# The last transposes of attention moved ahead of the value products, with one head normalised on VectorE

## The edit

In the last two rounds TensorE's order becomes: transposes of unit 14, value products of unit 13, low product of the first pair, transposes of unit 15, value products of unit 14, value products of unit 15. The transposes of unit 15 go into banks 0 and 1. Their second head is normalised by VectorE, their first one still by GpSimd. The low product of the first pair is written into banks 2 and 3, where it was in bank 6, so that the first mix product waits for both tanhs of that pair, where it waited for one. On VectorE the inputs of that low product come in the round of unit 14, and the two residual additions of sample 2 come behind the copy of unit 14's transposes.

```diff
@@ -257,6 +257,7 @@
     bq, bv, block = par0("bq", HP, 2), par0("bv"), par0("block")
     SCALE = CC ** -0.5
     HALF = [slice(0, CC), slice(CC, P)]
+    LAST_HEAD = (UNITS - 1, 1)
     HALF_PAIRS = [(h, copy) for h in range(2) for copy in range(2)]
 
     stats = sb("stats", [P, PAIRS, 6])
@@ -294,6 +295,9 @@
 
     def scores(g, h):
         return banks[2 * (g % 2) + h]
+
+    def turned_banks(g):
+        return banks[0:2] if g == UNITS - 1 else turned
 
     def both_scores(g):
         first = shared.psum[:, 4 * (g % 2) * C:4 * (g % 2 + 1) * C]
@@ -339,6 +343,7 @@
     probs_ready = sem("probs_ready")
     recip_ready = sem("recip_ready")
     norm_ready = sem("norm_ready")
+    last_norm_ready = sem("last_norm_ready")
     turned_ready = sem("turned_ready")
     pT_by_act = sem("pT_by_act")
     pT_by_dve = sem("pT_by_dve")
@@ -390,7 +395,8 @@
 
         for g in range(UNITS):
             for h in range(2):
-                normalise(g, h)
+                if (g, h) != LAST_HEAD:
+                    normalise(g, h)
 
             if g == UNITS // 2 + 1:
 
@@ -483,7 +489,15 @@
             if g > 1:
 
                 dve.wait_ge(attended, g - 1)
-            nc.vector.tensor_copy(row_half(g, 1), blocks(turned[1])).then_inc(pT_by_dve, 1)
+            nc.vector.tensor_copy(row_half(g, 1), blocks(turned_banks(g)[1])).then_inc(pT_by_dve, 1)
+
+        def normalise_last_head():
+            g, h = LAST_HEAD
+            dve.wait_ge(recip_ready, 2 * g + h + 1)
+            for q in range(QT):
+                n = 2 * h + q
+                row = probs[:, g % PROBS, h, q, :]
+                nc.vector.tensor_scalar(row, row, recip[:, g % 2, n:n + 1], None, ALU.mult).then_inc(last_norm_ready, 1)
 
         def add_residual(m, part):
 
@@ -514,6 +528,8 @@
         take("qq", 3)
         for g in range(UNITS):
             m, v = divmod(g, HP)
+            if g == UNITS - 1:
+                normalise_last_head()
             if g > 0:
                 take_pT(g - 1)
             if g in IN_SLOT:
@@ -521,9 +537,11 @@
             if g + 2 < UNITS:
                 row_max(g + 2)
             if g + 1 < UNITS:
+                if g == UNITS - 2:
+                    low_inputs(nc, dve, shared, 0)
                 for h in range(2) if g > 0 else (1,):
                     invert_sums(g + 1, h)
-            if m > 0 and v in (1, 2):
+            if 0 < m < B - 1 and v in (1, 2):
                 add_residual(m - 1, v - 1)
             if m == B - 2 and v == 3:
 
@@ -531,8 +549,9 @@
                 norm1.moments(nc, dve, X, 0)
             if m == B - 1 and v == 0:
                 norm1.normalise(nc, dve, X, 0)
+        for part in range(2):
+            add_residual(B - 2, part)
         take_pT(UNITS - 1)
-        low_inputs(nc, dve, shared, 0)
         for part in range(2):
             add_residual(B - 1, part)
         dve.wait_ge(residual_added, B)
@@ -587,7 +606,7 @@
             if g > 1:
 
                 act.wait_ge(attended, g - 1)
-            nc.scalar.copy(row_half(g, 0), blocks(turned[0])).then_inc(pT_by_act, 1)
+            nc.scalar.copy(row_half(g, 0), blocks(turned_banks(g)[0])).then_inc(pT_by_act, 1)
 
         take("qq", 0)
         take("qq", 1)
@@ -695,6 +714,9 @@
             if g == 0:
                 pe.wait_ge(ident_copied, 1)
                 wait_taken("z", 0)
+            elif g == UNITS - 1:
+
+                pe.wait_ge(probs_ready, 4 * g)
             else:
 
                 pe.wait_ge(pT_by_act, g)
@@ -702,11 +724,14 @@
             if g in IN_SLOT:
                 wait_taken(*IN_SLOT[g])
             for h in range(2):
-                pe.wait_ge(norm_ready, 4 * g + 2 * h + 2)
+                if (g, h) == LAST_HEAD:
+                    pe.wait_ge(last_norm_ready, QT)
+                else:
+                    pe.wait_ge(norm_ready, 4 * g + 2 * h + 2)
                 for k in range(QT):
                     for q in range(QT):
                         for r, rows in enumerate(HALF):
-                            ins = nc.tensor.transpose(blocks(turned[r])[:, (h * QT + k) * QT + q, :],
+                            ins = nc.tensor.transpose(blocks(turned_banks(g)[r])[:, (h * QT + k) * QT + q, :],
                                                       probs[rows, g % PROBS, h, q, k * P:(k + 1) * P],
                                                       ident[rows, rows])
             ins.then_inc(turned_ready, 1)
@@ -767,15 +792,23 @@
                 pe.wait_ge(pT_by_act, g)
                 pe.wait_ge(pT_by_dve, g)
                 product(*IN_SLOT[g])
-            if g > 0:
+            if g < UNITS - 2:
+                if g > 0:
+                    attend(g - 1)
+                turn(g)
+            elif g == UNITS - 2:
+                turn(g)
                 attend(g - 1)
-            turn(g)
+                pe.wait_ge(probs_ready, 4 * UNITS)
+                low_products(nc, pe, shared, 0, low_banks_of(shared, 0))
+            else:
+                turn(g)
+                attend(g - 1)
             if g == 0:
 
                 pe.wait_ge(probs_ready, 8)
                 shared.keep_clock(nc, banks[2], 3)
         attend(UNITS - 1)
-        low_products(nc, pe, shared, 0, low_banks_of(shared, 0))
         shared.keep_clock(nc, banks[0], 7)
 
     return Layer(sync, gpsimd, vector, scalar, tensor)
@@ -784,7 +817,7 @@
 def low_banks_of(shared, pair):
 
     if pair == 0:
-        return shared.banks[6][:, 0:P], shared.banks[6][0:MD, P:2 * P]
+        return shared.banks[2][:, 0:P], shared.banks[3][0:MD, 0:P]
     return shared.banks[4][:, 0:P], shared.banks[5][0:MD, 0:P]
 
 
@@ -1233,7 +1266,7 @@
             tokens = slice(0, T) if half is None else HALVES[half]
             w, src = (maa_w2g[0:MD], low2) if j == 4 else (maa_w2[:, j], low1)
 
-            pe.wait_ge(S["low_tanh"], 1 if half == 0 else 4 if j == 4 else 3)
+            pe.wait_ge(S["low_tanh"], 2 if half == 0 else 4 if j == 4 else 3)
             for c in range(CT):
 
                 if half == 1:
```

## The program it belongs to

```python
# layer 0: cross attention, per sample n, 8 heads of 64 channels, 256 x 256 scores
att = softmax(einsum('nhqc,nhkc->nhqk', q * scale, k * scale), axis=-1)
y   = einsum('nhqk,nhkc->nhqc', att, v)
x   = input + (einsum('co,nos->ncs', Wo, y) + bo)
# layer 1: the start of the RWKV layer
xa  = ln(x, ln1_w, ln1_b)
sx  = concatenate([state_row, xa[:, :-1]], axis=1) - xa
xxx = xa + sx * maa_x
t   = tanh(xxx @ maa_w1).reshape(B, L, 5, -1)        # the "low" product and its tanh
m   = einsum('blfd,fdc->blfc', t, maa_w2)            # the mix products
...
```

## Baseline

| what | value |
|---|---|
| time, median of 3 runs | 126.76 us (125.75 to 126.87) |
| the profiled execution: its own time / span of its slowest core | 126.79 us / 125.0 us |
| spans of the 8 cores | 122.6 to 125.0 us, core 0 the slowest |
| granted TensorE clock, mean over the span | 0.985 (core 0), 0.986 (core 4), 0.996 to 1.000 (the others) |
| busy: TensorE / VectorE / ScalarE / GpSimd | 88% / 69% / 53% / 39% of the span |
| the chain that ended last | TensorE 54%, VectorE 22%, ScalarE 10%, issue 6%, DMA 5% |

### Profiler output for the unedited kernel

How to read it: one execution, slowest core, us unless ns; L and a number is a source line. 1 busy time by engine, 2 the same in 40 slices (tenths; PEclk the granted TensorE clock), 3 DMA queues, 4 the chain that set the end, 5 groups by cost and what they waited for, 6 DMA issues and landing times.

```text
span 125.0 us, 2605 instructions; the slowest of 8 cores (122.6 to 125.0 us)
## 1 busy us (share of the span) xinstructions
PE 109.7 (88%) x914; PEld 72.3 (58%) x914; DVE 86.7 (69%) x207; ACT 66.3 (53%) x209; POOL 49.2 (39%) x103
## 2 busy tenths in 40 slices
PE   6979969999999899998885597999989999886890
PEld 2354736466765656655553354856757878652790
DVE  0343766596877768879785377693799999648953
ACT  4020398698898788866988216116343106424740
POOL 0000044255655553929649200033577896000000
PEclk9985999999999999999999999999999999999999
DMA  2986699940000000000000000000000000000002
GB/s 59 195 209 101 132 306 344 361 175 8 0 8 0 0 0 0 8 0 0 5 3 0 0 5 0 0 0 0 0 0 3 0 5 0 0 0 0 0 0 84
DMA packets 1980, 6.28 MB, mean 50 GB/s; under 512 B 432, under 2 KB 1584, under 8 KB 1840
## 3 DMA queue, kind: packets, MB, share of 16 engines
q1 hardware_dynamic: 1680, 5.79, 16.1%
q10 hardware_dynamic: 288, 0.33, 1.7%
HBM read 5.86 MB, written 0.26 MB: 49 GB/s over the span
## 4 chain that ended last, share of the span: by engine, by line
PE 54%; DVE 22%; ACT 10%; issue 6%; DMA 5%; ACTq 0%; DVEq 0%
PE psum L689 9%; PE psum L729 9%; ACT probs L565 6%; PE psum L709 6%; DMA params_sb<-params_dram 5%; PE psum L1223 4%; PE psum L143 3%; PE psum L669 3%; PE psum L659 3%; PE psum L1308 3%; DVE s L1033 3%; DVE neg_max L456 3%; DVE xj L962 2%; DVE pT L486 2%; PE psum L1243 2%
## 5 line engine op out<-in xcount | busy, mean ns | idle before, releaser
L388 POOL TENSOR_SCALAR probs<-probs,recip 128x256 f32<-128x256 f32 x64 | 29.6, 485 | 27.0 <-DVE recip L462 27.0
L565 ACT ACTIVATE probs<-psum,neg_max 128x256 f32<-128x256 f32 x64 | 29.7, 477 | 2.4 <-DVE neg_max L456 2.3
L456 DVE TENSOR_REDUCE neg_max<-psum 128x4 f32<-128x1024 f32 x16 | 19.5, 1218 | 2.3 <-PE psum L689 2.2
L729 PE MATMUL psum<-pT,z 128*64 128x256 f32 x128 | 17.3, 391 | 4.0 <-DVE pT L486 3.8
L689 PE MATMUL psum<-cd,qq 64*128 64x256 f32 x128 | 18.0, 397 | 0.4 <-ACT qq L574 0.2
L143 PE MATMUL psum<-idle 128*128 128x512 bf16 x42 | 13.8, 471 | 2.2 <-DVE idle L418 1.2
L729 PEld LDWEIGHTS psum<-pT,z 128*64 128x64 f32 x128 | 8.1, 136 | 11.9 <-issue 5.4
L932 POOL TENSOR_TENSOR rs<-r,s 128x256 f32<-128x256 f32 x15 | 11.6, 774 | 5.7 <-ACT r L1146 2.7
L565 ACT ACTIVATION_READ_ACCUMULATOR probs<-psum,neg_max 128x1 f32 x64 | 13.3, 207 | 0.0
L689 PEld LDWEIGHTS psum<-cd,qq 64*128 64x128 f32 x128 | 11.9, 186 | 2.1 <-issue 0.7
L709 PEld LDWEIGHTS psum<-ident,probs 64*128 64x128 f32 x256 | 9.4, 138 | 5.9 <-issue 5.8
(11 more groups left out here) (138 smaller groups left out, 164.4 us busy)
## 6 DMA issues: line engine op xcount, KB each, us to landing
params_sb<-params_dram SPq DMA_DIRECT2D x1, 4272.0 KB, 17.5
cd<-ctx_dram SPq DMA_DIRECT2D x2, 256.0 KB, 7.2
params_sb<-params_dram SPq DMA_DIRECT2D x1, 322.5 KB, 7.4
params_sb<-params_dram ACTq DMA_DIRECT2D x1, 260.0 KB, 5.8
X<-x_dram SPq DMA_DIRECT2D x1, 256.0 KB, 3.6
out_dram<-X SPq DMA_DIRECT2D x2, 128.0 KB, 1.7
params_sb<-params_dram ACTq DMA_DIRECT2D x1, 65.0 KB, 3.5
state_sb<-state_dram SPq DMA_DIRECT2D x1, 32.0 KB, 2.9
```

Source lines behind the costliest of these rows:

```text
L388: nc.gpsimd.tensor_scalar(row, row, recip[:, s, n:n + 1], 1.0, ALU.mult, ALU.mult)\
L456: nc.vector.tensor_reduce(neg_max[:, g % 2, :], both_scores(g), mybir.AxisListType.X, ALU.max, negate=True)\
L565: nc.scalar.activation(probs[:, g % PROBS, h, q, :], scores(g, h)[:, q * C:(q + 1) * C], ACT.Exp, bias=neg_max[:, s, n:n + 1], accum_out=s ...
L729: ins = nc.tensor.matmul(acc[m % 2][HALF[h]], z[:, m, k, 2 * v + h, :], pT[:, g % 2, h, k, :], start=v == 0 and k == 0, stop=v == HP - 1 a ...
```

## Measured

Slower: a run takes 2.3% more time than it did.

The changed kernel is slower: 129.41 us median of 5 runs (128.15 to 129.64) against 126.85 us of the kernel before, a ratio of 1.0227 with a 95% interval of 1.018 to 1.0275. The prediction had said 126.6 us, no change.

The account below looks back on a forecast made before the run. The prediction took the handover between engines at the end of attention as the bound: about -0.2 us there and +0.2 us for the mix product sum to about zero, so 126.6 us, range 125.8 to 127.2.

Parts of the forecast that it names:

- The two idle times ahead of the last value products: End of attention, TensorE waiting for VectorE's copies: 1.08 and 0.88 us can close; handover gains about 0.16, up to 0.25 us.
- GpSimd's fourth multiplication: Start of TensorE's new order: unit 14's transposes need it, at 65.36 + 1.84 = 67.20 us; TensorE is full from there.
- The first mix product, waiting for two tanhs: Behind the first pair's low product, on the chain of waits: waits for both tanhs, about 0.21 us more.
- The filler products would end about a microsecond early: Ahead of the next transposes: clock could fall, 2.9 us of products take twice as long, 129.5 us; slower by over 1%: 0.07.
- the term for the clock: TensorE's clock at the seam: could fall, giving 129.5 us, but no such fall seen at such gaps; not in the sum.

Follow-up runs that it names:

- the repair: Changed kernel with unit 13's value products ahead of unit 14's transposes and 11 filler products for 7: 127.81 us, and 127.95 us loaded anew.

## Afterwards

### Why the prediction was wrong

The main cause: TensorE's granted clock. The change opened two short gaps in TensorE's work at the seam, the first around the halves of unit 14's transposes, the second between the filler products and the second pair's transposes, and behind either a core's clock can drop to half for 3.4 us, at a price of 1.4 to 1.5 us each. In two profiles of the changed kernel 10 of 16 cores fell there, and in one of the kernel before none of 8. Counted over the whole kernel, a core had at least one stretch at half clock in 57 of 72 cases, against 52 of 192 in the kernel before; two or more in 36 of 72 against 5 of 192. The metric is the slowest of eight cores. In the five runs of the result that core had a mean clock of 0.956 to 0.973, which is three stretches in four runs and two in one, where the profiled run of before had 0.985, one. As an estimate, two more stretches at 1.4 us, less the 0.24 us that the change gained at the seam, make 2.6 us, and 2.56 us were measured. With the value products of unit 13 put back ahead of unit 14's transposes, and 11 filler products for 7, no core fell at the seam in two loadings, and the kernel took 127.95 us beside the changed kernel's 130.26 us.

Not every one of these stretches lies at the seam: of 19 in the two profiles of the changed kernel 11 do, 6 come after 113 us and 2 near the start. What brings the late ones about was not tried. With the repair there was one in 16 profiled cores, and in the kernel before one in 8.

The points of the prediction, one by one:

- The two idle times ahead of the last value products would close, and the low product of the first pair, moved in between, would eat most of it, for a gain of 0.16 to 0.25 us. Right: from the first pair's transposes of the next layer to the second pair's, 12.50 us became 12.26.
- GpSimd's fourth multiplication would hold the start of the new order. Right: it ended 4.20 us behind the start of the first pair's transposes (64.93 - 60.73), where 4.03 (67.20 - 63.17) was reckoned.
- The first mix product, waiting for two tanhs, would cost 0.21 us. Wrong in size and place: it did start later, 1.28 us behind the second pair's transposes instead of 1.14, so by 0.14 us, but the low product behind it started 1.89 us behind them in both kernels (72.99 to 74.88 after, 75.67 to 77.56 before). In the kernel before the weight load of that low product had been idle for 0.23 us until VectorE's inputs were there, and the delay went into that slack.
- The filler products would end about a microsecond early, TensorE would wait ahead of unit 14's transposes, and the clock could fall, for 129.5 us. This is what happened, at 129.41 us, and it had been left out of the sum, with a chance of 0.07 for slower by over 1%. That the figure came so close is in part luck: it doubled 2.9 us of products once, where one fall cost 1.4 to 1.5 us and the slowest core had about two more of them.

The step that failed is the term for the clock, put at nothing with the sentence "The page shows no such fall at gaps of this size." The runs showed about 2.8 us for it on the slowest core: 2.56 us lost in spite of the 0.24 us gained. The sentence compared single gaps, 1.1 us before and 1.1 us after. Before, each of them stood between dense blocks, and the longest stretch with little to do, ahead of the second pair's transposes, had its fillers up to the last moment. After, 1.11 us of idling, 0.44 us of transposes and 0.85 us of idling followed each other, and likewise 1.17 us of idling, half of unit 14's transposes (0.46 us) and 0.53 us of idling. That the fillers were there for this was on the page (L143, 42 instructions named for keeping the clock); that the change moved the low product away from ahead of them and ended the value products earlier, so that 7 were too few, was foreseen and not taken into the sum. The price also has to be taken for the slowest of eight cores, not for one.

Which core falls looks like chance. All eight cores of the changed kernel stood for the same 1.11 us, and two of them fell behind it in one profile and six in another. The Trainium skill (TensorE: Matmul & The Clock Gate, What's actually happening) describes a gate with two states, 1.2 and 2.4 GHz, that follows how busy the engine has been lately, judged on a beat that does not start with the kernel. The trace agrees on the two states: the windows show 0.50 and 1.00 and mixtures only where a window holds an edge. Cores with equal work falling or not is in line with the rest; what decides between them no run here shows.

Put back alone, unit 13's value products ahead of unit 14's transposes left the time at 129.46 us, with six of eight cores falling behind the second gap; 11 fillers alone gave 127.93 us, with three of eight falling behind the first. And the kernel before, with 2 fillers for 7, fell behind the gap so opened in two of eight cores. So the second gap alone is enough for the loss; the first brings falls too, but what they add to the slowest core's time is not shown.

Not settled: how much the repaired order is worth against the kernel before. From the first pair's transposes to the second pair's it takes 11.75 us, 0.75 us less than before, but its two loadings gave ratios of 1.0104 and 0.9876. In the profiled execution of either loading the slowest core was one that came to the first pair's transposes 4 to 7 us behind the earliest, held up in the first 18 us of the kernel.

### What to carry to other kernels

Products that only keep the clock belong to the wait that they cover: when a change moves work away from ahead of that wait, or ends it earlier, count the fillers again, from the end of the last real product to the start of the next. Read a change on eight cores by its slowest core: if two cores in eight fall, and each by itself, a fall somewhere among eight has a chance of about 0.9 (an estimate, 1 - 0.75^8). And before an order is blamed, look at a core whose clock held: if it is as quick as before, the order is not what costs the time.

### What the runs showed of the hardware

The stretches at half clock that the profiles record ahead of the kernel's last microseconds lasted 3.4 us each, but for three of 6.8 us near the start. Ahead of the falls at the seam no single idle time was over 1.2 us: two of them stood close together, with 0.44 to 0.47 us of work between. Single ones of 0.88 to 1.18 us between longer blocks brought no fall there in the kernel before.

A core that falls at the seam can fall again late: core 5 of the changed kernel at 75.5 and 116 us, and cores 2, 4 and 6 of its second profile each about 41 us behind the fall at the seam. The kernel before had such a late fall in one core of eight, the changed kernel in three of eight in either profile. Whether the change makes the late falls more likely was not tried.

Cores come unevenly out of the start. With the same program (the changed one with both gaps closed), core 3 of one profile reached the first pair's transposes 6.7 us behind core 2 (67.14 against 60.46 us), and core 7 4.3 us behind it. Core 3's second group of products waited 2.36 us for VectorE's moments; the rest is TensorE at half pace, as with the six filler products that took 2.74 us in core 7 and 1.47 us in core 2. The recorded clock does not show it: core 7's mean is 1.000. So a mean clock near 1 does not prove that a core was at full speed all the time; the durations of equal products do. In 10 of 24 executions of the kernel before, too, some core took over 125.5 us with a mean clock of 0.997 or more. On such an execution this outweighs everything that was changed here.
